# Sorted experts of a two-layer block: counting, two norms in a row, expert biases, result buffers and side work arranged anew

## What was changed

The two powers of the two norms become one: VectorE makes both variances from the first moments, GpSimd raises both to -1/2 in one operation, and ScalarE adds the layer-normalised row to X by a scale and a bias (it was GpSimd). The counts of a group are summed over its tiles on VectorE in three steps, so that `count` and `places` have one or two products where they had one for each tile or pair of tiles. The expert biases are loaded to all partitions, and ScalarE writes a block's into PSUM ahead of its products (`prefill`); the product with `e_b1` goes. `e_y` has four buffers. Side work is cut in smaller pieces and put at other ticks. ZT is laid out by batch (addresses alone).

```diff
@@ the two norms
-            def normalised_again(b):
-                for i in range(QT):
-                    dve.wait_ge(LN["z"], (B + b) * QT + i + 1)
-                    dve.tensor_tensor_reduce(e_zz[:, :], Z[:, i, :], Z[:, i, :], 1.0, 0.0, ALU.mult, ALU.add,
-                                             ms[:, i:i + 1]).then_inc(LN["ms"], 1)
...
-                dve.wait_ge(LN["rstd2"], b + 1)
-                for i in range(QT):
-                    dve.scalar_tensor_tensor(e_H[:, b * QT + i, :], Z[:, i, :], rs2[:, i:i + 1], row("norm_w"),
-                                             ALU.mult, ALU.mult).then_inc(LN["h"], 1)
+            def moments(b):
...
+                dve.tensor_scalar(ve2[:, 0, :], mv[:, at, 1], LN_EPS, None, ALU.add)
+                dve.tensor_scalar(ve2[:, 1, :], mv[:, at, 1], 1.0 + RMS_EPS, LN_EPS * RMS_EPS, ALU.mult, ALU.add
+                                  ).then_inc(LN["ve"], 1)
+            def weighted(b):
...
+                    dve.scalar_tensor_tensor(Z[:, i, :], X[:, n, :], mv[:, n, 0:1], row("norm_w"), ALU.subtract, ALU.mult
+                                             ).then_inc(LN["z"], 1)
+            def normalised_twice(b):
+                dve.wait_ge(LN["rstd"], B + b + 1)
...
+                    dve.tensor_scalar(e_H[:, b * QT + i, :], Z[:, i, :], rs2[:, 1, i:i + 1], None, ALU.mult
+                                      ).then_inc(LN["h"], 1)
@@ the residual, from GpSimd to ScalarE
-            def z_add(b):
-                pool.wait_ge(LN["h"], b * QT + QT)
-                xb = X[:, b * QT:(b + 1) * QT, :]
-                pool.tensor_tensor(xb, xb, Z[:, :, :], ALU.add).then_inc(LN["zadd"], 1)
+            def z_add(b, tiles=range(QT)):
+                act.wait_ge(LN["shift"], b + 1)
+                for i in tiles:
+                    xt = X[:, b * QT + i, :]
+                    one = act.activation(xt, xt, ACT.Identity, scale=e_ac[:, b, 0, i:i + 1], bias=e_ac[:, b, 1, i:i + 1])
@@ def count(g), places(g), TensorE
-                for t in range(GT):
-                    pe.matmul(PS[0:E0, 7, 0:1], e_own[2][:, g * GT + t, :], e_ones[:, 0:1], start=t == 0, stop=t == GT - 1)
...
-                for t in range(GT - 1):
-                    for u in range(t + 1, GT):
-                        last = pe.matmul(PS[:, 7, 64 + u * E0:64 + (u + 1) * E0], e_ones[:, :], e_own[2][:, g * GT + t, :],
-                                         start=False, stop=False, skip_group_check=True)
+                pe.matmul(PS[0:E0, 7, 0:1], e_c[:, 3, 3 + GT, :], e_ones[:, 0:1], start=True, stop=True)
...
+                last = pe.matmul(ranks, e_ones[:, :], e_c[:, 3, 3:3 + GT, :].rearrange("p t e -> p (t e)"), start=False,
+                                 stop=False, skip_group_check=True)
...
-                for t in range(GT):
-                    pe.matmul(PS[:, 7, 64 + t * E0:64 + (t + 1) * E0], e_nbB[:, :], e_tri[0:E0, 0:E0], start=False,
-                              stop=t == GT - 1, skip_group_check=True)
+                pe.matmul(PS[:, 7, 64:64 + GT * E0].rearrange("p (t e) -> p t e", e=E0), e_nbB[:, :],
+                          e_tri[0:E0, 0:E0].unsqueeze(1).to_broadcast([E0, GT, E0]), start=False, stop=True,
+                          skip_group_check=True)
@@ VectorE
+            def running_counts(g):
...
+                for n in range(3):
...
+                    dve.tensor_tensor(e_c[:, n + 1, 4:4 + GT, :], e_c[:, n, 4:4 + GT, :],
+                                      e_c[:, n, 4 - (1 << n):4 - (1 << n) + GT, :], ALU.add).then_inc(SP_["planned"], 1)
@@ def first(q), TensorE
-                if q >= 2:
-                    pe.wait_ge(SP_["swiglu"], 3 * (q - 2) + 2)
-                o = PS[:, 2 + q % 2, :]
+                pe.wait_ge(SP_["pre"], q + 1)
                 for k in range(KD):
-                    pe.matmul(o, e_zt[q % 3][:, k, :], w[:, 0, k, :], start=k == 0, stop=False)
-                pe.matmul(o, e_hot[:, g, n:n + 1].to_broadcast([32 + E0, P]), e_b1[:, :], start=False, stop=True
-                          ).then_inc(SP_["h"], 1)
+                    last = pe.matmul(PS[:, 2 + q % 2, :], e_zt[q % 3][:, k, :], w[:, 0, k, :], start=False,
+                                     stop=k == KD - 1, skip_group_check=True)
+                last.then_inc(SP_["h"], 1)
@@ ScalarE
+            def prefill(q):
...
+                expert[q] = act.value_load(e_of[0:1, g, n:n + 1], min_val=0, max_val=E0 - 1)
+                if q >= 2:
+                    act.wait_ge(SP_["swiglu"], 3 * (q - 2) + 2)
...
+                act.activation(PS[:, 2 + q % 2, :], expert_biases(g)[:, bass.ds(expert[q], 1), :].squeeze(1), ACT.Copy
+                               ).then_inc(SP_["pre"], 1)
...
             def out_of(q):
                 act.wait_ge(SP_["y"], q + 1)
-                wait_past(act, SP_[f"stored{q % 2}"], 16 * (q // 2))
-                act.activation(e_y[q % 2][:, :], PS[:, 4 + q % 2, 0:D], ACT.Copy).then_inc(SP_["y_out"], 1)
+                wait_past(act, SP_[f"stored{q % NY}"], 16 * (q // NY))
+                act.activation(e_y[q % NY][:, :], PS[:, 4 + q % 2, 0:D], ACT.Copy).then_inc(SP_["y_out"], 1)
...
             for q in range(GR * NB):
                 if q + 3 < GR * NB:
                     turned(q + 3)
+                early_tick(q)
                 if q + 2 < GR * NB:
                     gate(q + 2)
+                if q + 4 < GR * NB:
+                    prefill(q + 4)
                 out_of(q)
                 tick(q)
@@ m_tick(t), 8 ticks a unit: TensorE's side work between the FFN's products
+                if t == 60:
+                    pe.wait_ge(SP_["planned"], PLAN[0] + PL)
+                    turns(2, [0])
+                if t == 61:
+                    turns(2, [1])
@@ order on TensorE ahead of block 0
-            pe.wait_ge(SP_["planned"], PLAN[0] + PL)
-            turns(2)
+             logits(2)
             turn_logits(2)
-            pe.wait_ge(BR["own"], 3 * OWN)
-            turns(3)
             turned(0)
             turned(1)
             first(0)
-            logits(3)
+            pe.wait_ge(BR["own"], 2 * OWN + 1)
+            turns(3)
             turned(2)
@@ side work on VectorE in the loop over blocks
-                if q == 3:
+                if q == 7:
                     block_counts(1)
-                if q == 4:
+                if q == 9:
                     slots(1)
...
-                    if q == 30 + 3 * b:
-                        combine(dve, b)
-                        ln_moments(dve, 2, [b])
+                for k, part in enumerate([(0, 0, 2), (0, 2, 4), (0, 4, 6), (0, 6, 8)]):
+                    if q == 28 + k:
+                        combine(dve, 0, range(*part[1:]))
+                if q == 32:
+                    ln_stats(dve, 2, 0)
...
+                if q == 33:
...
+                    combine(dve, 1, range(0, 1))
+                if q == 34:
+                    combine(dve, 1, range(1, 3))
```

More of the change, by code:

```diff
@@ L94, in build_program @@
         R = keep("R", [P, NROWS])
-        ZT = [keep(f"ZT{h}", [P, KD, B * S], F32R) for h in range(2)]
+        stT, sb = arena()
+        ZT = sb("ZT", [P, B, 2, KD, S], F32R)
+        stT.close()
+        e_bb = keep("e_bb", [P, GR * E0, 2 * D])
         Z = keep("Z", [P, QT, D])
@@ L131, in build_program @@
         b_if = sb("b_if", [P, QT, 2])
-        b_d = sb("b_d", [P, 2, QT])
-        e_own = [sb(f"e_own{k}", [P, NT, E0]) for k in range(3)]
+        b_d = sb("b_d", [P, NT])
+        e_own = [sb(f"e_own{k}", [P, NT, E0]) for k in range(2)]
+        e_c = sb("e_c", [P, 4, 4 + GT, E0])
+        e_ac = sb("e_ac", [P, B, 2, QT])
         e_sel = sb("e_sel", [P, 2, GT, E0])
@@ L192, in build_program @@
         b_s2 = sb("b_s2", [P, NT, E0])
+        e_y2 = [sb(f"e_y{i}", [P, D]) for i in (2, 3)]
         e_wr = sb("e_wr", [P, NT, 2])
@@ L263, in build_program @@
         e_gs = sbe("e_gs", [P, D])
-        e_y = [sbe(f"e_y{i}", [P, D]) for i in range(2)]
+        e_y = [sbe(f"e_y{i}", [P, D]) for i in range(2)] + e_y2
         stE.close()
@@ L530, in scores @@
                         last = split_matmul(pe, sflat[:, 512 * c:512 * c + w],
-                                            [z[:, k, n * P:(n + 1) * P] for z in ZT],
+                                            [ZT[:, b, h, k, i * P:(i + 1) * P] for h in range(2)],
                                             [a[:, k, 512 * c:512 * c + w] for a in a_c], k == 0, k == KD - 1)
@@ L890, in stored_until, with expert_biases @@
         def stored_until(eng, q):
-            for i in range(2):
-                eng.wait_ge(SP_[f"stored{i}"], 16 * len(range(i, q, 2)))
-        BIAS_AT = [8, 11, 14, 17]
+            for i in range(NY):
+                eng.wait_ge(SP_[f"stored{i}"], 16 * len(range(i, q, NY)))
+        BIAS_AT = [13, 16, 19, 22]
+        def expert_biases(g):
+            return e_bb[:, g * E0:(g + 1) * E0, :]
         def attn_sems(tag):
@@ L1010, in m_hidden, with m_gelu @@
```

(59 more changed lines are left out.)

356 lines of the change are left out of this document (198 added, 158 removed).

## The program it belongs to

```python
x = x + _L0_xattn_ref(_layernorm(x), ctx, ...)      # attention over 1601 context rows, then an FFN (gelu)
x = x + _L0_ffn_ref(_layernorm(x), ...)             # the sorted experts
x = x + _L1_xattn_ref(_layernorm(x), ctx, ctx, mask, ...)   # 16 heads
x = x + _L1_ffn_ref(_layernorm(x), ...)             # 64 experts, 2 shared

def _L0_ffn_ref(x, norm_w, gate_w, gate_b, mlp1_w, mlp1_b, mlp2_w, mlp2_b):   # 8 experts, K = 2
    h = x * rsqrt(mean(x * x, -1) + eps) * norm_w
    logits = h @ gate_w.T + gate_b
    vals, idx = top_k(logits, K)
    wts = softmax(vals)
    t1 = einsum('td,efd->tef', h, mlp1_w) + mlp1_b
    glu, lin = minimum(t1[..., ::2], 7), clip(t1[..., 1::2], -7, 7)
    act = glu * sigmoid(1.702 * glu) * (lin + 1)
    y = einsum('tei,edi->ted', act, mlp2_w) + mlp2_b
    return x + sum(y[chosen] * wts)
```

## Where the time went without the edit

| | before |
|---|---|
| time, median of 3 | 1701.62 us |
| profiled execution, its own time | 1702.97 us |
| its span | 1701.2 us |
| TensorE (PE) busy | 1583.8 us, 93% |
| VectorE (DVE) busy | 1032.0 us, 61% |
| ScalarE (ACT) busy | 682.0 us, 40% |
| GpSimd (POOL) busy | 333.0 us, 20% |
| PE busy in 400 to 420 us | 7.46 us |
| PE busy in 560 to 600 us | 30.43 us |

### Its profile

The page is one execution under the profiler, slowest core; times in us unless marked ns, Lnnn a source line. Parts: engine busy times, 40 slices in busy tenths (PEclk is TensorE's granted clock), DMA queues, the critical chain, the costliest instruction groups (busy, mean ns, idle before and its releaser), DMA issues.

```text
span 1701.2 us, 25269 instructions
## 1 busy us (share of the span) xinstructions
PE 1583.8 (93%) x9060; PEld 1211.4 (71%) x9060; DVE 1032.0 (61%) x2426; ACT 682.0 (40%) x1455; POOL 333.0 (20%) x357
## 2 busy tenths in 40 slices
PE   4999999996989888999999999999999899999998
PEld 3888887884645445655666666666688799989997
DVE  5566554656334365677667667667555766666663
ACT  2223322321223234565666766667344222222221
POOL 2202001326122324230000000001221422332321
PEclk9999999987899999999999999999999899999999
DMA  8332010302124412001000000000102655545532
GB/s 270 135 97 88 10 58 15 136 1 74 52 85 119 117 50 62 22 5 39 4 13 17 20 11 1 26 1 1 39 18 50 136 125 117 113 111 108 121 86 66
DMA packets 77925, 111.42 MB, mean 65 GB/s; under 512 B 7431, under 2 KB 51797, under 8 KB 77797
## 3 DMA queue, kind: packets, MB, share of 16 engines
q1 hardware_dynamic: 74725, 101.34, 21.7%
q0 software_dynamic: 3072, 8.39, 1.6%
HBM read 90.84 MB, written 18.87 MB: 64 GB/s over the span
## 4 chain that ended last, share of the span: by engine, by line
PE 53%; DVE 4%; issue 3%; ACT 2%; DMA 1%; another core or an unknown queue 0%; POOL 0%; SPq 0%; DVEq 0%; ACTq 0%; POOLq 0%
PE PS L67 11%; PE PS L68 10%; PE PS L69 10%; PE PS L2412 6%; PE PS L2424 5%; PE PS L2400 5%; PE PS L2439 2%; ACT c_pr L2508 1%; PE PS L1189 1%; DMA d_wb<-wscratch 1%; PE PS L1208 1%; DVE c_sm L2617 1%; DVE c_c L2592 0%; DVE c_pr L2626 0%
## 5 line engine op out<-in xcount | busy, mean ns | idle before, releaser
L1794 ACT ACTIVATE d_hf<-PS,C 128x512 f32<-128x512 f32 x160 | 108.3, 689 | 274.1 <-PE PS L69 259.7
L2517 ACT ACTIVATE c_pt<-PS 100x512 f32<-100x512 f32 x256 | 139.2, 595 | 144.8 <-PE PS L2412 137.2
L67 PE MATMUL PS<-d_w,d_h 128*128 128x256 f32 x640 | 185.8, 290 | 11.2 <-DVE X L1866 9.8
L861 POOL CAST d_h<-d_hf 128x512 fp32r<-128x512 f32 x160 | 126.0, 799 | 320.6 <-DVE d_hf L1876 254.4
L68 PE MATMUL PS<-d_w,d_h 128*128 128x256 f32 x640 | 183.0, 286 | 0.0
L69 PE MATMUL PS<-d_w,d_h 128*128 128x256 f32 x640 | 182.8, 286 | 0.0
L2508 ACT ACTIVATE c_pr<-c_sm,c_mn 128x400 f32<-128x400 f32 x256 | 158.4, 626 | 29.7 <-DVE c_mn L2617 29.7
L2617 DVE CUSTOM_DVE_ANT_0 c_sm<-PS,c_mw 128x400 f32<-128x400 f32 x256 | 136.1, 569 | 30.2 <-PE PS L2400 22.5
L339 POOL TENSOR_TENSOR rs<-ve,halfneg 128x4 f32<-128x4 f32 x16 | 16.8, 1051 | 628.3 <-DVE ve L334 628.3
L2412 PE MATMUL PS<-ident,c_pr 128*100 128x128 f32 x1024 | 139.7, 280 | 0.0
L1876 DVE TENSOR_TENSOR d_hf<-d_hf,d_wb 128x512 f32<-128x512 f32 x128 | 92.5, 733 | 71.7 <-ACT d_hf L1794 69.2
(11 more groups left out here) (295 smaller groups left out, 3154.8 us busy)
## 6 DMA issues: line engine op xcount, KB each, us to landing
d_wb<-wscratch SPq DMA_DIRECT2D x64, 512.0 KB, 7.8
a_cT<-ctxT SPq DMA_DIRECT2D x4, 1601.0 KB, 6.6
a_nat<-ctx SPq DMA_DIRECT2D x4, 1536.0 KB
zs<-e_zero SPq DMA_DIRECT2D x2, 2944.0 KB, 21.2
ys<-e_y SPq DMA_DIRECT2D x46, 128.0 KB
e_z<-zs SPq DMA_DIRECT2D x10, 512.0 KB, 4.1
d_w1r<-l_w SPq DMA_DIRECT2D x10, 512.0 KB, 3.9
d_w2r<-l_w SPq DMA_DIRECT2D x10, 512.0 KB, 5.0
```

Of the source, the lines that this page charges most:

```text
L67: pe.matmul(out, w[0], x[0], start=first, stop=False)
L861: i = eng.tensor_copy(mem["h"][b % 2][0][:, m, :], mem["hf"][:, m, :])
L1794: act.activation(memD["hf"][:, m, :], PS[:, m, :], ACT.Silu, bias=C[:, b1 + g * 4 + m:b1 + g * 4 + m + 1]).then_inc(DM["act"], 1)
L2517: act.activation(c_pt[u % 2][0:KW, h, :, i * P:(i + 1) * P], PS[0:KW, BT + h, :].rearrange("p (t q) -> p t q", q=P), ACT.Copy).then_inc(F[ ...
```

## Timing with the edit

Change in run time: -4.2%.

The changed kernel takes 1632.09 us, the median of 9 runs (1630.81 to 1640.09). The kernel before took 1705.95 us in the runs beside it (median of 10, 1699.97 to 1710.82). The ratio is 0.9582, with a 95% interval of 0.9563 to 0.9601.

The account below looks back on a forecast made before the run. The prediction took TensorE to bound the sorted experts except where it waits. Its terms, 20 + 12 + 10 + 8 = 50 us saved, less 5 us for ScalarE, gave 1657 us, range 1640 to 1679.

Parts of the forecast that it names:

- the term for the counting: Sorted experts: one product replacing the counting products on ones and the places, with the count columns, saves 12 us of TensorE work.
- The bias product: Sorted experts' blocks: taking out this 503 ns product saves 20 us, at 0.42 us of each steady block.
- The pieces of the weighted sums: Block stage: combines cut in pieces return about 8 of the 12.6 us that TensorE waited for e_ht.
- The start: Before the blocks: one power, turns inside the last FFN pass, blocks 0 and 1 ahead of the fourth batch: about 10 us.
- The 5 us taken off for ScalarE: Expert blocks: ScalarE's added work, about 1.8 us busy a block, fits but answers later; 5 us off the gain.
- The way to a slower kernel through ScalarE's queue: Expert blocks: bias write and register load between gate and result, pace 4.4 us instead of 3.6, 1710 us; slower 0.03.
- Nothing else changes but addresses: Outside the sorted experts, roughly 360 to 650 us of the span, the change alters only addresses.

## Afterwards

### Why the prediction was right about the direction and wrong about the size

**The main cause of the 74 us is TensorE work taken out of the sorted experts, in two parts of 24 to 30 us each: the counting products and the bias products.** Four parts of the change were undone one at a time in the changed kernel. How much longer it then took, in us, by the medians, by the ratios to the runs of the kernel before beside each, and by the spans of the profiled executions:

| undone alone in the changed kernel | medians | ratios | spans |
|---|---|---|---|
| the old counting and places products put back (1661.2 us) | 29.1 | 28.3 | 24.2 |
| a product of the old bias product's shape put into each block (1661.6 us) | 29.5 | 25.2 | 28.0 |
| the weighted sums of two batches in one piece each (1645.8 us) | 13.7 | 11.4 | 9.6 |
| two batches' turns at their old places in the start (1637.5 us) | 5.4 | 3.4 | 5.3 |
| the four together | 77.7 | 68.4 | 67.1 |
| the whole change (1632.1 us) | 73.9 | 71.3 | 69.5 |

Worked out from the 95% intervals, a difference of two ratios is good to 4 to 6 us. So the four account for the whole within their noise and within what their sizes depend on each other. The fourfold buffers of the result, the residual on ScalarE and the side work put at other ticks were not run by themselves.

**The failed step is the term for the counting, put at 12 us, where 24 to 29 were measured.** The prediction added the 9.2 us of a row of 56 products on ones and the 2.8 us of a row of places. Two things were missed.
- The row with 56 records and 9.2 us was taken for both groups of tokens. A product of this kind has two records, one group has 28 such products, and the first group's stood ahead of the window that was read. The two groups took 8.4 and 9.2 us for the pair products alone. Counting the products in the code (28 a group) beside the records in the row would have shown it.
- The products behind them were not charged. TensorE counted without a break, and its granted clock fell on the way, to a mean of 0.76 in the first count and 0.68 in the second; it was 0.72 for 10.5 and 13.1 us behind them. A block's four first products took 3.62 and 3.29 us there and 1.88 elsewhere. The changed kernel has 1.00 in both of the first group's stretches. From the trace, the two counts with their places and the slower products behind them sum to about 26 us: 8.4 for the first count, 4.2 for the FFN products and first places behind it (10.78 us before, 6.58 after), 9.2 for the second, 3.1 for two blocks, 1.5 for the second places.

**The bias product was put at 20 us, and it is worth 25 to 29.5 in the changed kernel.** The 0.42 us booked for a block was the time from the product's start to the next operation's. The right measure is the block's period with it and without it, 3.60 and 3.02 us: 0.58 us, times 46 blocks 27 us. Left out of the kernel before, it gave 19.8 us (1685.96 us). In that kernel's block stage TensorE's idle time was 30.9 us against 25.1 and its granted clock 0.87 against 0.93, but an execution with the bias product in place and only the layout of `ZT` changed had 27.7 us and 0.89. So why the product is worth less in that kernel, and whether it is by more than noise, stays open.

**The pieces of the weighted sums were put at 8 us and measured 10 to 14.** The prediction took all 12.6 us of TensorE's waits for `e_ht` (VectorE's copy of a block that was turned back) for waits behind these sums. Only 7.2 of them are; 5.4 are a stall during GpSimd's scatters that the pieces do not touch. The mechanism itself held: in one piece VectorE's work delays `e_ht`, and TensorE waits 8.9 us in that part in place of 2.6. That is 6.3 us; the clock is 0.83 over the 20 us around the second wait and 1.00 in the changed kernel, and the blocks in it are slower. That the booked 8 came near is in part luck.

**The start was put at 10 us, and about 8.5 are left for it.** The first stored result came 22.0 us earlier. 10.9 of those are the first group's counting, and about 2.5 are bias products of the first blocks (2.6 with the product put back, 2.4 with it left out of the kernel before). Of the other 8.5, the places of the turns are 2.6 (5.4 us in time by the medians), and about 1.4 is the fourth batch's logits, which only moved behind this landmark. The single power, the smaller plan ahead of the scatters, and the residual moved off GpSimd were not separated. Two new waits, 6.26 us for the logits and 2.10 us for the first rows back from DRAM, keep the start from giving more.

**The 5 us taken off for ScalarE did not happen as a loss that any row shows.** Its write takes 601 ns, it is busy 1.8 us a block as estimated, and its gate sits idle 53.1 us waiting for VectorE. The way to a slower kernel through ScalarE's queue did not occur: the period is 3.02 us, not 4.4. The cost of that write alone was not run.

**"Nothing else changes but addresses" was not quite so.** 8.1 us of the 69.5 of span lie behind the last stored block. About 2.9 came before the last stage; the granted clock over the first 30 us behind the last stored block was 0.89 before and 1.00 after. The other 5.2 came in the last stage. ZT's layout alone, tried in the kernel before, changed nothing (1706.42 against 1705.77 us), and with only the bias product left out of the kernel before this stretch was 4.4 us shorter too, so it moves by microseconds from one execution to the next. What of it belongs to the change stays open.

### What to carry to other kernels

Many tiny products are dear twice: each pays its weight load (here 112 ns at full clock and 213 at half, for 8 columns of result), and in both counts of this kernel the clock fell to half although the engine read as busy, so sum on another engine first, here VectorE, and give TensorE one product. When a product leaves a steady loop, read its worth from the loop's period (0.58 us here, where start to start gave 0.42). Before a wait is put down to a piece of work, look in the timeline whether that work runs at the time. Before a row carries a term, count in the code how many instructions it should have, and check that the window holds all of them.

### What the runs showed that was not expected

- The granted clock fell while TensorE was busy 9.20 of 9.20 us (0.76) and 10.00 of 10.00 us (0.68), with almost nothing but weight loads of 128 columns and products of 8. It was 1.00 over the first 2 us of the second count's pair products and 0.50 over its last 5. It did not fall over the same count done in 0.80 us.
- While GpSimd issues its indirect transfers, one each 1.25 to 1.27 us, the other engines stand still together for 5 to 12 us, and the profile names none that they could wait for ("issue", "remote", or another engine that stands still itself). In the changed kernel, around 460 us (scatters of group 1), timeline of several engines:

```profile
461.13 0.38 ACT L1346 ACTIVATE e_y<-PS 128x256 f32<-128x256 f32 x1 [7.40 <-remote]
...
461.79 0.96 POOL L1423 DMA_INDIRECT zs<-e_H,e_at  x1 [0.30 <-issue]
...
464.38 0.69 PE L1197 MATMUL PS<-ident,e_z 128*128 128x128 f32 x2 [6.43 <-issue]
...
465.44 0.76 DVE L1618 TENSOR_SCALAR e_hf<-PS 128x256 f32<-128x256 f32 x2 [10.28 <-remote]
```

  The same comes back at 522 us with the gathers (TensorE 5.55 us), and the kernel before had 5.39 us at 482 (scatters) and 6.08 at 577 (gathers). The two stalls are the 12.0 us at TensorE's line L1197, which so is not new but stood at another line before. They are explained in time, not in cause; nothing was run on them. They are nearly all that is left to gain from waits in the stage: the changed kernel's clock is 0.74 over 450 to 470 and over 515 to 535 us, with TensorE busy 10.6 and 10.9 of the 20 us, and 1.00 over all the rest.
